# Two layers of graph attention: block loads of rows kept for the residual, paired stores, paired masks, normalisers of four graphs

### What does this kernel compute?

```python
def L0(h, adj, Wq, bq, Wk, bk, Wv, bv, beta):      # layer 1
    q, k, v = heads(h @ Wq + bq), heads(h @ Wk + bk), heads(h @ Wv + bv)
    s = q @ k.T / sqrt(32) + beta * adj
    s = where(adj > 0, s, -9e15)
    return softmax(s) @ v

def L1(h, adj, Wq, Wk, Wv, bv, Wo, bo):            # layer 2
    q, k, v = heads(h @ Wq.T), heads(h @ Wk.T), heads(h @ Wv.T + bv)
    s = q @ k.T / sqrt(384) + 2 * adj
    s = where(any(s != 0, axis=-1), s, -inf)
    return nan_to_num(softmax(s)) @ v @ Wo.T + bo

h = relu(layernorm(x)); x = x + L0(h, adj, ...)
h = relu(layernorm(x)); x = x + L1(h, adj, ...)
```

### What does the change do?

- Rows are loaded for four graphs by one DMA of 768 KB into a ring of six such blocks, 12 graphs ahead, and stay there until the residual is added. The second load of the rows (`xres`) is gone. A block's load waits until the last graph of the block that used its place has its residual added, and in layer 2 also until the rows' stores have landed.
- Results are stored for two graphs by one DMA in every second step.
- The masks of layer 1 are made for two graphs by two instructions in every second step, into two banks of PSUM; the scores' four banks are now one tensor.
- Means and reciprocal roots are computed for four graphs at once, in every fourth step; the statistics run nine graphs ahead instead of seven.
- The order on DVE in layer 1 changes: the next rows' low part goes ahead of the normalisation of the output, and the statistics behind it; one head's scores come behind the mask.
- The weights are staged in the scores ring (four places instead of three), and converted one in each of seven steps.
- The class that kept positions is gone; positions are plain integers in both versions.

The diff, cut to its core:

```diff
-LOAD, STAT, ROOT, TURN, SPLIT = 8, 7, 6, 5, 4
+
+LOAD, STAT, ROOT, TURN, SPLIT = 12, 9, 6, 5, 4
 SCORE, EXP, LOW, ATTEND, LATE, STORE = 4, 5, 6, 7, 8, 9
 W_Q, W_K, W_V, W_O = range(4)
 DMA = 16
 RING = 4
-
-
+BLOCKS_IN = 6
+LAST_STEP = PASSES - 1 + STORE
+
+
...
         beta_col = sb("beta_col", [P, 1])
-        half_neg = sb("half_neg", [P, 2])
+        half_neg = sb("half_neg", [P, BG])
         log_scale = sb("log_scale", [P, 1])
         one_exp = sb("one_exp", [P, 1])
         all_equal = sb("all_equal", [P, 1])
-        xin = sb("xin", [P, 2, BG, D])
-        xres = sb("xres", [P, RING, D])
+        xin = sb("xin", [P, BLOCKS_IN, BG, D])
         stats = sb("stats", [P, 2, 6])
-        mean_var = sb("mean_var", [P, 2, 2, 2])
-        var_eps = sb("var_eps", [P, 2, 2])
-        rstd = sb("rstd", [P, 2, 2])
-        neg_mean = sb("neg_mean", [P, 2, 2])
+        mean_var = sb("mean_var", [P, 2, BG, 2])
+        var_eps = sb("var_eps", [P, 2, BG])
+        rstd = sb("rstd", [P, 2, BG])
+        neg_mean = sb("neg_mean", [P, 2, BG])
...
-        ps_s = [bank(f"ps_s{j}") for j in range(UNIT)]
+        rows32 = y
+
+        ps_s = ctx.enter_context(nc.psum_tensor("ps_s", [P, UNIT, 512], F32))
...
-        hidden = ps_s[0][:, HEADS // UNIT * P:(HEADS // UNIT + 1) * P]
-
...
+        def stage(n):
+            return scores[:, n % RING].rearrange("p h k -> p (h k)")[:, 0:KT * D]
+
+        def rows_of(k):
+            return xin[:, k // BG % BLOCKS_IN, k % BG, :]
+
...
-            def load_residual(s, n, k):
-                ...
-                sp.dma_start(xres[:, k % RING, :], rows_in[layer][at]).then_inc(s_xres[k % RING], DMA)
...
+            def load_rows(b):
+
+                at = BG * b % GRAPHS
+                if b >= BLOCKS_IN:
+
+                    before = BG * (b - BLOCKS_IN + 1)
+                    if layer_of(before - 1) == 0:
+                        sp.wait_ge(s_sum, before)
+                    else:
+                        sp.wait_ge(s_out, before - GRAPHS)
                     sp.nop(nofuse=True)
+                if layer_of(BG * b) == 1:
+
+                    for n in range(2):
+                        sp.wait_ge(s_store[n], DMA * (at // BG + 1))
+                        sp.nop(nofuse=True)
+                sp.dma_start(xin[:, b % BLOCKS_IN, :, :],
+                             rows_in[layer_of(BG * b)][at:at + BG].rearrange("g n m -> n g m")) \
+                    .then_inc(s_x[b % BLOCKS_IN], DMA)
+
...
+            def store(k):
+
+                layer, at = layer_of(k), k % GRAPHS
+                sp.wait_ge(s_out if layer else s_sum, at + 2)
                 sp.nop(nofuse=True)
+                sp.dma_start(rows_out[layer][at:at + 2].rearrange("g n m -> n g m"), y[:, k % RING:k % RING + 2, :]) \
+                    .then_inc(s_store[k // 2 % 2], DMA)
...
+            def step(t):
+                if (t + LOAD) % BG == 0 and t >= 0 and layer_of(t + LOAD) is not None:
+                    load_rows((t + LOAD) // BG)
+                if t % BG == 0 and BG <= t and layer_of(t + BG) is not None:
+                    load_adj(t // BG + 1)
+                if t % 2 == 0 and layer_of(t - STORE - 1) is not None:
+                    store(t - STORE - 1)
+                if layer_of(t - LOW) is not None:
+                    turn_probs(t - LOW, 1, s_lo_first, s_lo_last)
+                if layer_of(t - EXP) is not None:
+                    turn_probs(t - EXP, 0, s_hi_first, s_hi_last)
+
...
-            def normaliser(s, k):
-
-                b = k // 2 % 2
-
-                pool.wait_ge(s_mean, s.nth(k + 2))
-                if some(s.nth(k - 2)):
-
-                    pool.wait_ge(s_h, s.nth(k - 2))
+            def normaliser(k):
+
+                b, count = k // BG % 2, k // BG + 1
+
+                pool.wait_ge(s_mean, k + BG)
+                if k >= 2 * BG:
+
+                    pool.wait_ge(s_h, k - BG)
                 pool.nop(nofuse=True)
                 nc.gpsimd.tensor_scalar(neg_mean[:, b, :], mean_var[:, b, :, 0], -1.0, 0.0, ALU.mult, ALU.add) \
                     .then_inc(s_neg, 1)
                 nc.gpsimd.tensor_scalar(var_eps[:, b, :], mean_var[:, b, :, 1], EPS, 1.0, ALU.add, ALU.mult) \
                     .then_inc(s_ln, 1)
-                pool.wait_ge(s_ln, s.nth(k, 1, 1))
+                pool.wait_ge(s_ln, 2 * count - 1)
                 nc.gpsimd.tensor_tensor(rstd[:, b, :], var_eps[:, b, :], half_neg[:, :], ALU.pow).then_inc(s_ln, 1)
-                pool.wait_ge(s_ln, s.nth(k, 1, 2))
-                pool.wait_ge(s_neg, s.pair(k) + 1)
+                pool.wait_ge(s_ln, 2 * count)
+                pool.wait_ge(s_neg, count)
                 pool.nop(nofuse=True)
                 nc.gpsimd.tensor_tensor(neg_mean[:, b, :], neg_mean[:, b, :], rstd[:, b, :], ALU.mult) \
                     .then_inc(s_rstd, 1)
 
...
-                roots = g % 2 == 0 and layer_of(n, g + ROOT) is not None
+                roots = (t + ROOT) % BG == 0 and t >= 0 and layer_of(t + ROOT) is not None
...
+            def add_residual(k):
+
+                pool.wait_ge(s_y, k + 1)
+                nc.gpsimd.tensor_tensor(y[:, k % RING, :], y[:, k % RING, :], rows_of(k), ALU.add).then_inc(s_sum, 1)
+
...
+            def hide(k):
+
+                if k % BG == 0:
+
+                    dve.wait_ge(s_adj[k // BG % 2], DMA * (k // BG // 2 + 1))
                     dve.nop(nofuse=True)
+                nc.vector.tensor_scalar(hidden, adj_in[:, k // BG % 2, k % BG:k % BG + 2], 0.0, MASKED,
+                                        ALU.is_le, ALU.mult).then_inc(s_hidden, 1)
+
+            def make_bias(k):
+
+                dve.wait_ge(s_hidden, k // 2 + 1)
+                nc.vector.scalar_tensor_tensor(bias[:, k // BG % 2, k % BG:k % BG + 2],
+                                               adj_in[:, k // BG % 2, k % BG:k % BG + 2], beta_col[:, 0:1], hidden,
+                                               ALU.mult, ALU.add).then_inc(s_bias0, 1)
+
...
+                if layer_of(t) == 0:
+                    values_low(t)
+                    if late is not None:
+                        reciprocals(t - LATE)
+                    rows_low(t + SPLIT)
+                    if late is not None:
+                        normalise(t - LATE)
+                    if t + SPLIT < len(weights):
+                        weight_low(t + SPLIT)
+                    statistics(t + STAT)
+                    qk_low(t, 0)
+                    aggregate(t + STAT)
+                    qk_low(t, 1)
                     if scored:
+                        scores_free(k)
+                        scores_and_tops(k, SHIFTED, HEADS, s_top_last)
+                    if t % 2 == 0:
+                        hide(t)
                     if scored:
+                        scores_and_tops(k, 0, SHIFTED - 1, None)
+                    if t % 2 == 0:
+                        make_bias(t)
+                    if scored:
+                        scores_and_tops(k, SHIFTED - 1, SHIFTED, s_top_first)
                 else:
+                    if late is not None:
+                        reciprocals(t - LATE)
+                        normalise(t - LATE)
+                    if t < 0:
+                        weight_low(t + SPLIT)
+                    if layer_of(t) == 1:
+                        values_low(t)
+                    if layer_of(t + SPLIT) is not None:
+                        rows_low(t + SPLIT)
+                    if layer_of(t) == 1:
+                        qk_low(t, 0)
+                    if late == 1:
+                        attn_low(t - LATE)
+                    if t == -SPLIT:
+                        statistics(BG)
+                        aggregate(BG)
+                    if layer_of(t + STAT) is not None:
+                        statistics(t + STAT)
+                    if layer_of(t) == 1:
+                        qk_low(t, 1)
+                    if layer_of(t + STAT) is not None:
+                        aggregate(t + STAT)
                     if scored:
+                        scores_free(k)
+                        scores_and_tops(k, 0, SHIFTED, s_top_first)
                     if late == 1:
+                        finish(t - LATE)
                     if scored:
+                        scores_and_tops(k, SHIFTED, HEADS, s_top_last)
+
+            program(step)
```

More of the change, by code:

```diff
@@ L19 @@
 GRAPHS = 64
+PASSES = 2 * GRAPHS
 BG = 4
-BLOCKS = GRAPHS // BG
 TOK = BG * P
@@ L42, with layer_of @@
 RING = 4
[L45 to L68, removed]
+BLOCKS_IN = 6
+LAST_STEP = PASSES - 1 + STORE
+def layer_of(k):
+    return k // GRAPHS if 0 <= k < PASSES else None
 def two_layers(nc, x, adj, weights, q_bias, k_bias, v_bias, beta, v1_bias, o_bias, out):
@@ L129, in two_layers @@
         zero_top = ps_o[:, HEADS * VW + 4:HEADS * VW + 4 + HEADS]
-        hidden = ps_s[0][:, HEADS // UNIT * P:(HEADS // UNIT + 1) * P]
-        s_w = [sem(f"s_w{n}") for n in range(3)]
```

(193 more changed lines are left out.)

491 lines of the change are left out of this document (165 added, 326 removed).

### Where does the old version spend its time?

How to read it: one execution, slowest core, us unless ns; L and a number is a source line. 1 busy time by engine, 2 the same in 40 slices (tenths; PEclk the granted TensorE clock), 3 DMA queues, 4 the chain that set the end, 5 groups by cost and what they waited for, 6 DMA issues and landing times.

```text
span 1090.7 us, 39294 instructions
## 1 busy us (share of the span) xinstructions
PE 997.2 (91%) x14016; PEld 658.5 (60%) x14016; DVE 891.6 (82%) x4498; ACT 879.2 (81%) x1865; POOL 790.0 (72%) x905
## 2 busy tenths in 40 slices
PE   1789999999999999998999999989999999999956
PEld 0446666666666665665666666666666666666643
DVE  4689899899999998987788788877888878877762
ACT  3479899999999998988788788777887878877761
POOL 1048999999999998988776667665766757676671
PEclk9999999999999999999899999999999999999986
DMA  7139999999999999998878778886879787898894
GB/s 250 37 67 199 208 205 215 214 211 215 216 215 210 209 218 214 178 209 174 193 159 159 157 170 173 149 181 141 173 162 180 156 181 159 162 164 136 156 160 96
DMA packets 477971, 191.85 MB, mean 176 GB/s; under 512 B 409168, under 2 KB 477776, under 8 KB 477776
## 3 DMA queue, kind: packets, MB, share of 16 engines
q1 hardware_dynamic: 477776, 189.33, 86.7%
HBM read 63.44 MB, written 25.17 MB: 81 GB/s over the span
## 4 chain that ended last, share of the span: by engine, by line
PE 38%; DMA 7%; POOL 6%; DVE 4%; issue 2%; ACT 2%; SPq 1%; DVEq 0%; POOLq 0%; ACTq 0%
PE ps_qk L825 16%; PE ps_v L825 10%; DMA probsT<-probs 7%; PE ps_o L891 4%; PE ps_turn L816 4%; PE ps_s L874 3%; POOL probs L411 3%; POOL rstd L379 1%; DVE attnT L715 1%; PE ps_qk L822 1%; ACT attnT L559 1%; PE ps_v L822 1%; DVE stats L610 1%; DVE scores L665 1%; DVE y L724 0%
## 5 line engine op out<-in xcount | busy, mean ns | idle before, releaser
L665 DVE CUSTOM_DVE_ANT_0 scores<-ps_s,bias 128x128 f32<-128x128 f32 x1536 | 342.5, 286 | 0.4 <-issue 0.2
L825 PE MATMUL ps_qk<-hT,w 128*128 128x512 f16 x1152 | 270.1, 380 | 0.0
L532 ACT ACTIVATE scores<-scores,log_top 128x128 f32<-128x128 f32 x768 | 237.2, 392 | 1.6 <-POOL log_top L405 1.4
L398 POOL TENSOR_TENSOR scores<-scores,top 128x768 f32<-128x768 f32 x128 | 188.3, 1471 | 43.4 <-DVE top L665 43.4
L417 POOL TENSOR_TENSOR probs<-scores,probs 128x768 f16<-128x768 f32 x128 | 210.7, 1646 | 12.1 <-ACT probs L547 5.1
L825 PE MATMUL ps_v<-w,hT 128*128 128x384 f16 x1152 | 214.2, 333 | 0.0
L411 POOL TENSOR_TENSOR probs<-scores,probs 128x768 f16<-128x768 f32 x128 | 211.1, 1649 | 3.2
L825 PEld LDWEIGHTS ps_qk<-hT,w 128*128 128x128 f16 x1152 | 113.0, 98 | 123.0 <-issue 1.3
L891 PE MATMUL ps_o<-vals,probsT 128*128 128x33 f16 x4608 | 137.9, 178 | 33.3 <-DMA probsT<-probs 32.8
L825 PEld LDWEIGHTS ps_v<-w,hT 128*128 128x128 f16 x1152 | 115.0, 100 | 72.2 <-issue 6.5
L891 PEld LDWEIGHTS ps_o<-vals,probsT 128*128 128x128 f16 x4608 | 128.7, 96 | 49.6 <-DMA probsT<-probs 45.1
(11 more groups left out here) (60 smaller groups left out, 1447.1 us busy)
## 6 DMA issues: line engine op xcount, KB each, us to landing
xin<-in_x_dram SPq DMA_DIRECT2D x64, 192.0 KB, 3.3
xres<-in_x_dram SPq DMA_DIRECT2D x64, 192.0 KB, 3.2
x<-y SPq DMA_DIRECT2D x64, 192.0 KB, 4.1
xin<-x SPq DMA_DIRECT2D x64, 192.0 KB, 3.2
xres<-x SPq DMA_DIRECT2D x64, 192.0 KB, 3.5
out_dram<-y SPq DMA_DIRECT2D x64, 192.0 KB, 3.5
adj_in<-in_adj_dram SPq DMA_DIRECT2D x32, 256.0 KB, 3.3
probsT<-probs SPq DMA_TRANSPOSE x256, 4.3
```

What stands on the lines that cost most here:

```text
L398: nc.gpsimd.tensor_tensor(t, t, top[:, k % RING, 0:SHIFTED].unsqueeze(2).to_broadcast([P, SHIFTED, P]), ALU.subtract).then_inc(s_shift, 1)
L532: ins = nc.scalar.activation(t, t, ACT.Exp, bias=log_top[:, k % RING, j:j + 1])
L665: ins = nc.vector.tensor_tensor_reduce(scores[:, k % RING, h, :], ps_s[j][:, P * u:P * (u + 1)], bias[:, s.parity(q), r, :], SCALES[layer_ ...
L825: ins = nc.tensor.matmul(dst, stationary(a, t), moving(b, t), start=(row is None and t == 0 and n == 0), stop=(t == KT - 1 and n == 2))
```

### How fast was the old version?

| | |
|---|---|
| median of 3 runs | 1092.83 us (1092.62 to 1095.97) |
| profiled execution | 1092.49 us |
| its span | 1090.7 us |
| mean granted TensorE clock | 0.978 |
| PE busy | 997.2 us (91%) |
| DVE busy | 891.6 us (82%) |
| ACT busy | 879.2 us (81%) |
| POOL busy | 790.0 us (72%) |
| DMA moved | 191.85 MB, mean 176 GB/s |

### Did it help?

Run time went up by 3.3%.

The changed kernel took 1128.5 us (median of 4 runs, 1127.16 to 1136.02) against 1093.85 us before: ratio 1.0329, 95% interval 1.0281 to 1.0376. It is slower. The profiled execution has a span of 1127.3 us against 1090.7.

The account below looks back on a forecast made before the run. The prediction took PE as the bound, but loosely. Its terms summed as 1092.8 - 11 (layer 1) - 12 (layer 2) + 6 (burst) + 2 (start) = 1078 us, range 1055 to 1100.

Parts of the forecast that it names:

- PE is the bound, with about 16 and 19 us of idle time to be won in the two layers: Both layers: PE bounds loosely; at most some 16 and 19 us of its idle time can be won, except at ramps.
- Layer 1 wins 11 us from fewer normalisers, fewer issues and fewer bytes: Layer 1: 26 us off POOL, one SP issue less each step and 192 KB less a graph give -11 us.
- Layer 2 wins 12 us, as PE's waits halve with the normalisers: Layer 2: half as many normalisers remove half of PE's wait for the transposes behind them, -12 us.
- The burst costs 0.2 us in each of 32 blocks, 6 us in all: Every fourth step: rows, adjacency and stores issued ahead of the transposes cost 0.2 us in each of 32 blocks, +6 us.
- the strongest way to the other side: 1.4 MB ahead of transposes costs PE 1.1 us in each of 32 blocks, 35 us; about 1107 us; slower 0.17.
- The start costs 2 us more: Kernel start: it needs four graphs' statistics, charged at +2 us.

### Why was the prediction wrong?

**Main cause.** The change put 768 KB of rows, 256 KB of adjacency and 384 KB of results into one step in four: 1,408 KB issued within 2 us by SP, just ahead of the transposes of the probabilities, where the fullest step of the kernel before had 832 KB. In layer 1 a transpose issued behind them took 7.1 to 9.3 us to land (median 8.2), against a median of 4.0 for all transposes of the run, and PE, ready for it after 5.1 us, stood still: 29.7 us in 300 us of layer 1, 3.0 us in each block of four steps. With the same DMAs, the same sizes and the same engine code, and only the rows and the adjacency put on steps of their own, the kernel took 1069.8 us instead of 1128.5 and PE waited 1.4 us in the same 300 us. So the bunching costs 57 to 59 us (5.2% when each of the two is held against the kernel before that ran beside it, 59 us between their medians), and the change with its copies spread is a gain of about 2% over the kernel before (ratio 0.9806, interval 0.9734 to 0.9879). With the rows loaded one graph at a time, so that the fullest step has 832 KB as before the change, it took 1074.8 us (ratio 0.9848, interval 0.9783 to 0.9913), so by the medians most of that gain does not come from a thinner fullest step.

The points of the prediction, one by one:

- *PE is the bound, with about 16 and 19 us of idle time to be won in the two layers.* PE was the bound, but its idle time is a little too small a measure of what can be won. With the copies spread, a step of layer 1 took 6.60 us against 6.90 before, on a floor of 6.55 that single steps of the kernel before showed: 0.30 x 64 = 19 us. The lengths of the steps gave that bound, 0.35 x 64 = 22 us, where the idle time gave 16. (The trace with the copies spread is of the fastest of its four runs, 1065.9 us, so the 19 us may be a little high.)
- *Layer 1 wins 11 us from fewer normalisers, fewer issues and fewer bytes.* A gain of this kind exists, and was masked: it appears only once the burst is thinned out. Which of the three brought it no run separates. The POOL time of one normaliser grew from 1.62 us for two graphs to 1.93 us for four (320.41 to 322.34 us in the kernel after), so POOL was freed of 32 x 1.62 - 16 x 1.93 = 21 us in a layer, not 26. The sum had halved the number of normalisers and left out that each got longer.
- *Layer 2 wins 12 us, as PE's waits halve with the normalisers.* Wrong in size: 55 steps won 2.4 us. POOL's wait for statistics did fall from 73.1 us to 30.5, and the weight loads waited 9 times instead of 17, but for 9.0 us in all instead of 13.0: 1.0 us each, not 0.76. One step in four took 9.60 us, where two had taken 9.14 and 9.16. Half as many waits are not half the waiting. Spreading the copies changed this little (9.56 us), so this remainder is not the burst's.
- *The burst costs 0.2 us in each of 32 blocks, 6 us in all.* This is the step that failed. It costs 4.2 us in each block of layer 1 from step 16 on (the four steps add up to 30.6 us after, 26.4 with the copies spread), 4.9 us in all up to step 16, and next to nothing in layer 2 (55 steps took 482.5 us, and 482.0 with the copies spread). The prediction had seen the 1.4 MB and named it as the strongest way to the other side, at 1.1 us a block and 1107 us; the direction of that rival came true, but its price, too, was a quarter of the measured one, in twice the blocks. The 0.2 us were priced from a row of the kernel before, 5.27 us for two transposes behind 832 KB, read as the time that these took. That row is of SP's queue: it is the time in which SP issued the two, up to the end of the second issue. The first of them (issued at 311.02 us) landed after 6.7 us, and PE stood 1.89 us for it in that very block, as these rows of the kernel before show (DMA issues of 311.0 to 311.2 us; order of time; waits in 150 to 450 us):

```profile
probsT<-probs SPq DMA_TRANSPOSE x1, 6.7
```

```profile
317.78 1.07 PE L891 MATMUL ps_o<-vals,probsT 128*128 128x33 f16 x36 [1.89 <-DMA probsT<-probs]
```

```profile
PEld ps_o L891 <- DMA probsT<-probs: 16.3, 21, 2.4
```

So before the change, too, PE waited for these very transposes in layer 1, and its step at that place took 7.50 us against a floor of 6.55. There was no slack left to absorb more: the median landing was 5.4 us and PE was ready after 4.9. In the changed kernel the landing is 8.2 us and PE is ready after 5.1, which leaves the 3 us of waiting. In layer 2 the same burst delays the transpose nearly as much, 7.8 us, but PE is ready only after 9.1, as its step is longer there, and does not wait. What decides is the landing less the time until PE is ready, layer by layer.

- *The start costs 2 us more.* The term was too small: the first value matmul came at 34.9 us instead of 30.1, 4.8 us later. The 2.7 us that were left at step 16 are near the forecast by luck, as they hold this loss, the gain of the steps and the first bursts together; with the copies spread step 16 came 2.2 us earlier than before, though its first value matmul came 4.1 us later.

**What the stall brought with it.** Not all of the 4.2 us a block is waiting. After a stall of 4.23 us nine value matmuls took 2.04 us instead of 1.63, and the granted clock of the ten microseconds around it was 0.83, while it was 1.00 in the sixteen after (busy time, granted clock third from the end):

```profile
308.00:318.00 10.00, 5.77 (x73) 3.66 (x62) 4.40 (x30) 5.04 (x11) 6.77 (x6) 0.83 1.00 180
318.00:334.00 16.00, 16.00 (x291) 11.20 (x288) 14.41 (x73) 15.58 (x35) 12.99 (x15) 1.00 0.58 109
...
150.00:450.00 300.00, 270.31 (x4024) 179.42 (x4022) 238.15 (x1299) 255.04 (x548) 244.25 (x236) 0.94 0.85 166
```

Over 150 to 450 us PE was busy 270.31 us for 4024 matmuls, 67.2 ns each; with the copies spread 298.46 us for 4703, 63.5 ns each, at a clock of 1.00. The difference on 4024 matmuls is 15 us in ten blocks, 1.5 us a block (an estimate: busy times overlap their neighbours a little). PE's 3.0 us of waiting and the slower clock behind it, 4.5 us together by this estimate, cover the 4.2.

**The rivals.** The new order on DVE and POOL is not the main cause: with DVE's old order the kernel took 1123.3 us in one run, and PE still waited 25.2 us of the 29.7; and with both orders as changed but the copies spread the kernel gained. Some of the length of the stall does go with DVE's order (the stalled step took 9.22 us instead of 9.93 in that run). That DVE waited 53.0 us for ACT in layer 1 looked like a sign of it, but the wait fell to 12.7 us when only the copies were spread; it was the stall passed on. Nor is the large DMA the cause: as four DMAs of 192 KB in the same step it took 1126.9 us. What counts first is the amount in one step: 1,408, 1,152, 832 and 768 KB gave 1128.5, 1112.8, 1074.8 and 1069.8 us. In the kernel before, bunching alone, by issuing its four row loads together, cost 16 us (1106.1 us, ratio 1.0130, interval 1.0057 to 1.0202): the mechanism is there without the rest of the change. That it costs less there, at the same 1,408 KB, isn't explained; the number and the size of the row loads made no difference that the times show, DVE's order and the place of the transposes within the step may be a part.

The Trainium skill, in "DMA: Bandwidth & Descriptors", section "Queues, rings and completion order", says that each DMA engine consumes the descriptors of a ring in ring order. This case's trace agrees: loads, stores and transposes all come from SP, and in one block of layer 1 of the changed kernel the last of the 1,408 KB landed at 309.6 us and the first transpose behind them, issued at 303.1, at 312.4. The same page's rule, in the section "Bandwidth", to batch DMAs to 1 MiB or more for at least 75% of peak is about the rate of a transfer by its size. In this case going from 192 to 768 KB brought nothing that the times show (1126.9 us as four loads, 1128.5 as one); PE waited for a transfer of another kind behind them.

### What carries over to other kernels?

When an engine waits for a transfer that shares a queue with others, count the bytes issued ahead of it in the fullest step, not the mean: dropping 13% of all bytes and merging DMAs lost 3.3%, and moving two of the merged DMAs by a step or more made it a gain of 2%. Read two times from the trace before, both from the issue of that transfer: when it lands, and when the busiest engine is ready for it. What a delay costs is what it puts the first behind the second, here 3 us a block in layer 1 and nothing in layer 2; where the engine already waits, price any delay at its full length, and add what the clock takes after a stall. A row of the issuing engine's queue gives the time of issue, not of landing. Before giving a merged load the step at which its block begins, list what else starts at a block's beginning and put each on a step of its own.

### What did the runs show of the hardware that was not expected?

- A DMA transpose behind 1,408 KB of copies on the same queue landed 7.1 to 9.3 us after its issue in layer 1, behind 1,152 KB in 7.2 (median), behind 832 KB in 5.4; the median of all transposes of the run was 4.0.
- The granted clock falls with a stall of PE of only some 4 us: 0.83 on average over 308 to 318 us, where PE was idle 4.2 us, and 1.00 in 318 to 334. The first three weight loads of the value matmuls behind the stall came 0.32 us apart (314.15, 314.47, 314.79 us), which for 384 columns is the level of 1.2 GHz; in steps without a stall all nine matmuls took 1.63 us, the level of 2.4 GHz.
- A reciprocal root by power on POOL costs little more for four columns than for two: 1.02 us for 128x4, 0.70 us for 128x2.
- One DMA of 768 KB took SP 0.83 us to issue, one of 192 KB about 0.5; four of 192 KB together took 1.96 to 3.2 us. The changed kernel took the same time with four as with one (1126.9 and 1128.5 us).
